# The second layer norm's result, rounded with tokens on partitions and turned as bf16 integers by DMA

**Profile.** The page is one execution under the profiler, slowest core; times in us unless marked ns, Lnnn a source line. Parts: engine busy times, 40 slices in busy tenths (PEclk is TensorE's granted clock), DMA queues, the critical chain, the costliest instruction groups (busy, mean ns, idle before and its releaser), DMA issues. The chain is left out here.

```text
span 1034.1 us, 17833 instructions
## 1 busy us (share of the span) xinstructions
PE 827.6 (80%) x5353; PEld 358.3 (35%) x5356; DVE 716.3 (69%) x2003; ACT 599.3 (58%) x844; POOL 243.0 (23%) x284
## 2 busy tenths in 40 slices
PE   7867559999899989999999727268889878659585
PEld 4533213333333333333332114134445434332253
DVE  3669948888888879888885034356466655348797
ACT  2432327666676656676667605138466755439885
POOL 2000001122112211122112211222333211117166
PEclk9877659999999999999999959569899988769899
DMA  6546241222222212211210044955777675412012
GB/s 225 162 151 194 60 144 46 80 66 65 88 81 70 64 57 68 78 55 49 86 42 23 32 149 121 168 135 140 203 209 201 188 195 175 151 35 95 1 66 98
DMA packets 82024, 111.45 MB, mean 108 GB/s; under 512 B 24709, under 2 KB 55690, under 8 KB 78858
## 3 DMA queue, kind: packets, MB, share of 16 engines
q1 hardware_dynamic: 77322, 101.88, 34.1%
q10 hardware_dynamic: 4608, 8.39, 2.3%
HBM read 66.51 MB, written 42.94 MB: 106 GB/s over the span
## 5 line engine op out<-in xcount | busy, mean ns | idle before, releaser
L851 ACT ACTIVATE sb_probs<-sb_st_ps 128x1024 f32<-128x1024 f32 (+3 forms) x384 | 290.4, 809 | 151.5 <-PE sb_st_ps L781 142.9
L675 DVE CUSTOM_DVE_ANT_0 sa_unused<-sa_mx_ps,sa_mask 128x512 bf16<-128x512 f32 (+3 forms) x512 | 222.2, 486 | 36.1 <-PE sa_mx_ps L657 30.4
L657 PE MATMUL sa_mx_ps<-sa_k_aug,sa_q_aug 96*128 96x512 bf16 (+3 forms) x768 | 212.4, 340 | 28.0 <-DVE sa_part_max L679 12.1
L781 PE MATMUL sb_st_ps<-sa_q_aug,sa_k_aug 98*128 98x512 bf16 (+3 forms) x768 | 187.8, 330 | 26.8 <-SPq L739 10.1
L888 POOL TENSOR_SCALAR_AFFINE_SELECT sb_probs<-sb_probs 128x512 f32<-128x512 f32 x128 | 81.5, 637 | 482.2 <-ACT sb_probs L851 482.0
L679 DVE TENSOR_REDUCE sa_part_max<-sa_mx_ps 128x1 f32<-128x512 f32 x256 | 164.6, 683 | 39.2 <-PE sa_mx_ps L657 37.6
L796 PE MATMUL sb_u_ps<-sb_probs,sa_v_aug 128*32 128x512 f32 (+3 forms) x1536 | 165.0, 503 | 0.1
L657 PEld LDWEIGHTS sa_mx_ps<-sa_k_aug,sa_q_aug 96*128 96x128 bf16 x768 | 69.9, 98 | 174.5 <-DVE sa_part_max L675 96.0
L1312 ACT ACTIVATE tl_probs<-tl_st_ps 77x1024 f32<-77x1024 f32 x64 | 64.9, 1015 | 79.8 <-PE tl_st_ps L1210 79.8
L781 PEld LDWEIGHTS sb_st_ps<-sa_q_aug,sa_k_aug 98*128 98x128 bf16 x768 | 61.5, 98 | 110.4 <-ACT sb_probs L851 55.3
L1170 PE MATMUL tl_w_ps<-tl_wo_f,tl_un_f 128*128 128x256 f32 x128 | 36.4, 441 | 48.6 <-POOL tl_un_f L1384 48.6
(11 more groups left out here) (150 smaller groups left out, 1061.8 us busy)
## 6 DMA issues: line engine op xcount, KB each, us to landing
u_self<-sb_u_sb ACTq DMA_DIRECT2D x32, 256.0 KB, 3.3
u_cross<-tl_u_sb SPq DMA_DIRECT2D x32, 256.0 KB, 4.5
q_parts<-pj_parts SPq DMA_DIRECT2D x8, 768.0 KB, 3.6
sa_q_aug<-q_parts SPq DMA_DIRECT2D x16, 384.0 KB
xq_parts<-tl_parts SPq DMA_DIRECT2D x8, 768.0 KB, 6.6
tl_q_aug<-xq_parts SPq DMA_DIRECT2D x16, 384.0 KB, 5.2
pj_xT<-in_xT SPq DMA_DIRECT2D x8, 512.0 KB, 4.3
sa_q_aug<-q_parts SPq DMA_DIRECT2D x16, 256.0 KB
```

The costliest lines, as they stand in the source:

```text
L657: mm = pe.matmul(self.mx_ps[:, f % NMAX, at:at + w], self.q_aug[0:ROWS, g, h, c * P:(c + 1) * P], self.k_aug[0:ROWS, g, k0:k0 + w], start= ...
L675: last = nc.vector.tensor_tensor_reduce(self.unused[:, off:off + w], scores_in, self.mask[:, TH - w:TH], 1.0, -3.0e38, ALU.add, ALU.max, s ...
L781: mm = pe.matmul(st_ps[:, x, y, 0:w], k_aug[0:ROWS + 2, g, kb * P:(kb + 1) * P], q_aug[0:ROWS + 2, g, 2 * x + y, half * TH + q0:half * TH ...
L851: nc.scalar.activation(probs[:, u % NBUF, 2 * x:2 * x + 2, 0:w], st_ps[:, x, :, 0:w], ACT.Exp, scale=QK_SCALE).then_inc(exp_done, 1)
```

**Timings so far.**

| | before |
|---|---|
| time, median of 3 runs | 1038.71 us (1038.38 to 1043.93) |
| the profiled execution: time | 1035.79 us |
| its span in the trace | 1034.1 us |
| PE busy | 827.6 us (80%) |
| DVE busy | 716.3 us (69%) |
| ACT busy | 599.3 us (58%) |
| POOL busy | 243.0 us (23%) |
| DMA moved | 111.45 MB |

**Reference program.**

```python
# x: (4, 1024, 256), context: (4, 77, 256)
x = layernorm(x + self_attention(x))             # 16 heads, causal
x = layernorm(x + cross_attention(x, context))   # the "second layer norm"
x = layernorm(x + ffn(x))

def quant_per_tensor(x):                         # one scale for the whole tensor
    scale = max(max(abs(x)), 1e-6) / 127
    return round(x / scale), scale
def qlinear(x, w, b):
    xq, sx = quant_per_tensor(x)
    wq, sw = quant_per_tensor(w)
    return (xq @ wq.T + b) * (sw * sx)
def ffn(x):
    h = gelu(qlinear(x, w1, b1))                 # 256 -> 1024
    return qlinear(h, w2, b2)                    # 1024 -> 256
```

**Modification.**

`tail` no longer turns the second layer norm's result; the tile `x2T` in SBUF and DRAM, its copies, its stores and its loads go. `ffn` takes the halves in their order, rounds `residual` itself, with tokens on partitions, into bf16 integers (`xi`), and SP turns each 128 x 128 block of these with a DMA transpose into `xTq`, eight for each half. The matmuls wait for the transposes. POOL and DVE share the rounding as before (two halves on DVE).

```diff
 # tail, PE
-                        if g == 2 and half(i - 3):
-                            transpose("t_g", i - 3, x)
 # tail, ACT
-            def take_transposed_g(n, c):
-                act.wait_ge(s["t_g"], 2 * n + c + 1)
-                need(act, x2T_stored[n % 2], 16 * (n // 2))
-                nc.scalar.activation(x2T[:, n % 2, c, :], w_ps[:, bank_of["t_g", n, c], :], ACT.Copy
-                                     ).then_inc(s["x2T_taken"], 1)
 # tail, SP
-                        if half(i - 3) and i - 3 < N - 2:
-                            store_x2(i - 3)
 # ffn
-    HALVES = [N - 2, N - 1] + list(range(N - 2))
+    HALVES = list(range(N))
+        xr = m.sb("xr", [P, 2, NT, D])
+        xi = m.sb("xi", [P, 2, NT, D], BF16)
 # ffn, SP
-            def load_x(p):
-                need(sp, x_q, p - 1)
-                sp.dma_start(xT[:, p % 2], x2T[HALVES[p]]).then_inc(x_in[p % 2], 16)
+            def turn_x(p):
+                sp.wait_ge(x_q, p + 1)
+                need(sp, mm1, (p - 1) * HC)
+                for c in range(KC):
+                    for k in range(NT):
+                        sp.dma_start_transpose(xTq[:, p % 2, c, k * P:(k + 1) * P],
+                                               xi[:, p % 2, k, c * P:(c + 1) * P]).then_inc(x_in[p % 2], 16)
...
-            for p in range(2, 4):
-                load_x(p)
+            for p in range(2):
+                turn_x(p)
...
-            for p in range(4, N):
-                load_x(p)
+            for p in range(2, N):
+                turn_x(p)
 # ffn, PE
-                pe.wait_ge(x_q, n + 1)
+                pe.wait_ge(x_in[n % 2], 16 * KC * NT * (n // 2 + 1))
 # ffn, POOL (halves 2 to 7)
-                pool.wait_ge(x_in[n % 2], 16 * (n // 2))
-                nc.gpsimd.tensor_scalar(xT[:, n % 2], xT[:, n % 2], inv[:, 0:1], MAGIC, ALU.mult,
+                nc.gpsimd.tensor_scalar(xr[:, n % 2], residual[:, HALVES[n]], inv[:, 0:1], MAGIC, ALU.mult,
                                         ALU.add).then_inc(x_round, 1)
-                pool.wait_ge(mm1, (n - 1) * HC)
+                pool.wait_ge(x_in[n % 2], 16 * KC * NT * (n // 2))
                 pool.wait_ge(x_round, n + 1)
-                nc.gpsimd.tensor_scalar(xTq[:, n % 2], xT[:, n % 2], MAGIC, None, ALU.subtract).then_inc(x_q, 1)
+                nc.gpsimd.tensor_scalar(xi[:, n % 2], xr[:, n % 2], MAGIC, None, ALU.subtract).then_inc(x_q, 1)
 # ffn, DVE (halves 0 and 1)
-                nc.vector.tensor_scalar(xT[:, n], xT[:, n], inv[:, 0:1], MAGIC, ALU.mult, ALU.add).then_inc(x_round, 1)
+                nc.vector.tensor_scalar(xr[:, n], residual[:, HALVES[n]], inv[:, 0:1], MAGIC, ALU.mult, ALU.add
+                                        ).then_inc(x_round, 1)
...
-                nc.vector.tensor_scalar(xTq[:, n], xT[:, n], MAGIC, None, ALU.subtract).then_inc(x_q, 1)
+                nc.vector.tensor_scalar(xi[:, n], xr[:, n], MAGIC, None, ALU.subtract).then_inc(x_q, 1)
```

More of the change, by code:

```diff
@@ L73, in program @@
         b2_parts=dram("b2_parts", [PARTS, D], BF16),
-        x2T=dram("x2T", [B, 2, P, KC, TH], F32),
     )
@@ L88, in program @@
         xmax = keep.enter_context(nc.sbuf_tensor("xmax", [P, 2 * B * NT], F32))
-        x2T = keep.enter_context(nc.sbuf_tensor("x2T_kept", [P, 2, KC, TH], F32))
         weights = dict(q=keep.enter_context(nc.sbuf_tensor("wq_int", [P, 2, KC * H], BF16)),
                        scale=keep.enter_context(nc.sbuf_tensor("w_scale", [P, 2], F32)))
-        tail(nc, keep, io, scratch, ident, residual, x2T, xv, xmax, weights, ctx_stored)
+        tail(nc, keep, io, scratch, ident, residual, xv, xmax, weights, ctx_stored)
         context.close()
-        ffn(nc, keep, io, scratch, ident, residual, x2T, xmax, weights, out)
+        ffn(nc, keep, io, scratch, ident, residual, xmax, weights, out)
 class Maker:
@@ L902, in scale_of, with tail @@
     nc.vector.tensor_scalar(scale, largest, MIN_RANGE, 1.0 / QP, ALU.max, ALU.mult).then_inc(done, 1)
-def tail(nc, keep, io, scratch, ident, residual, x2T, xv, xmax, weights, ctx_stored):
+def tail(nc, keep, io, scratch, ident, residual, xv, xmax, weights, ctx_stored):
     N = 2 * B
@@ L962, in tail @@
             "attn_g", "o_g", "y_g", "stats_g", "seen_g", "mv_g", "var_g", "mean_g", "rstd_g", "shift_g", "xn_g",
-            "t_g", "x2T_taken", "xmax_done",
+            "xmax_done",
             "w_max", "w_all_max", "w_scaled", "w_inverted", "w_round", "w_done")}
@@ L970, in tail @@
         sums_in = [m_.sem(f"sums_in{j}") for j in range(2)]
-        x2T_stored = [m_.sem(f"x2T_stored{j}") for j in range(2)]
         block = ctx.enter_context(nc.Block())
@@ L988, in tail @@
         inv_cross = scratch["inv_cross"].rearrange("b f x t -> (b f) x t")
-        x2T_dram = scratch["x2T"].rearrange("b f p c t -> (b f) p c t")
         banks = [("o_f", 0, 0), ("o_f", 0, 1), ("o_f", 1, 0), ("o_f", 1, 1), ("t_f", 0, 0), ("t_f", 0, 1),
@@ L998, in tail @@
                 banks += [("t_f", i + 3, c)] if half(i + 3) else []
-                banks += [("t_g", i - 3, c)] if half(i - 3) else []
             banks += [("o_f", i + 4, c) for c in range(2) if half(i + 4)]
@@ L1002, in tail @@
         bank_before = {x: banks[k - 2] if k >= 2 else None for k, x in enumerate(banks)}
-        bank_taken = {"o_f": s["y_f"], "t_f": s["xnT_f"], "q_f": s["q_taken"], "o_g": s["y_g"], "t_g": s["x2T_taken"]}
+        bank_taken = {"o_f": s["y_f"], "t_f": s["xnT_f"], "q_f": s["q_taken"], "o_g": s["y_g"]}
         @block.sync
@@ L1078, in load_g_inv @@
                     sp.dma_start(inv_g[:, c, :], heads(inv_cross, n, c)).then_inc(g_in[n % 2], 16)
-            def store_x2(n):
-                sp.wait_ge(s["x2T_taken"], 2 * n + 2)
-                sp.dma_start(x2T_dram[n], x2T[:, n % 2]).then_inc(x2T_stored[n % 2], 16)
             sp.dma_start(all_sums[:, :], scratch["u_self"].rearrange("b f g (h r) t -> (b f g h) r t", r=VW)[:, HD, :]
@@ L1147, in _ @@
                             load_q(i + 2, 0)
-                        if half(i - 3) and i - 3 < N - 2:
-                            store_x2(i - 3)
-            for j in range(2):
-                sp.wait_ge(x2T_stored[j], 16 * (N // 2 - 1))
         @block.tensor
@@ L1174, in transpose @@
             def transpose(name, n, c):
-                pe.wait_ge(s["xn_f"] if name == "t_f" else s["xn_g"], n + 1)
+                pe.wait_ge(s["xn_f"], n + 1)
                 t_ps = open_bank(name, n, c)
@@ L1364, in _ @@
                                 take_transposed_f(i + 3, x)
-                            if half(i - 3):
-                                take_transposed_g(i - 3, x)
                         if g == 3 and x == 1 and half(i - 2):
@@ L1559, in _, with ffn @@
                                                 ).then_inc(s["w_done"], 1)
-def ffn(nc, keep, io, scratch, ident, residual, xT, xmax, weights, out):
+def ffn(nc, keep, io, scratch, ident, residual, xmax, weights, out):
     N = 2 * B
     HH = HC // 2
-    HALVES = [N - 2, N - 1] + list(range(N - 2))
+    HALVES = list(range(N))
     with ExitStack() as ctx:
@@ L1607, in ffn @@
         block = ctx.enter_context(nc.Block())
-        x2T = scratch["x2T"].rearrange("b u p c t -> (b u) p c t")
         outv = out.rearrange("(n k p) d -> n p k d", k=NT, p=P)
```

**Effect.** New time over old: 1.0434, so slower.

| | before | after |
|---|---|---|
| median (4 runs each) | 1040.01 us (1038.38 to 1043.93) | 1086.35 us (1082.59 to 1087.82) |
| ratio, 95% interval | | 1.0434 [1.0393, 1.0476] |
| span of the profiled execution | 1034.1 us | 1086.1 us |
| PE busy | 827.6 us | 843.2 us |
| ACT busy | 599.3 us | 594.7 us |

The kernel is 4.3% slower, 46 us by the medians. First the page of the kernel after: the chain that ended last, by engine and by line, and the groups of the first product and of GELU (busy us, mean ns of one, then the idle time before them and what ended it).

A forecast was written before the change was run, and what follows sets the result against it. The prediction took a chain of waits at the tail's end, then ScalarE's GELU pace, as limits, with the DMA queue replacing ScalarE after the change. It summed 1038.7 + 30 - 3 = 1066 us, 8 times in 10 between 1033 and 1086 us.

The forecast's parts named there:

- the queue takes over from ScalarE's GELU: First feed-forward stage: the DMA queue, at 8.6 us per half against GELU's 5.4 us, sets the pace; 30 us lost.
- one transpose costs 1.08 us: Feed-forward halves: partly overlapping transposes each cost about the mean of 0.76 us issue and 1.4 us landing, 8.6 us per half.
- 1.4 us gained at the end of the attention tail: After the last row maxima: removing TensorE's turn and ScalarE's copies takes 1.4 us off the chain of waits.
- 3 us inside it: Inside the attention tail: removing turns, copies and stores saves an estimated 3 us over the six earlier halves.
- the way to the other side: Feed-forward stage: transposes of about 0.5 us fit under GELU, start about 3 us later, 1033 us; faster by over 0.5%: 0.19.

**Why the prediction was right in its direction and short in its size.**

The change slows the kernel because it sends 64 DMA transposes, one for each 128 x 128 block, through one DMA queue, and each holds that queue for 1.23 us, 1.27 us from start to start. With one transpose for each half of 512 tokens, 8 in all, the same data turned in the same way, the queue was held 1.24 us for each and the kernel took 1043.8 us instead of 1086.35 us. The forecast was 1066 us; the measured time lies at the upper end of the stated range, 1033 to 1086 us.

- Forecast: the queue takes over from ScalarE's GELU as what sets the first feed-forward stage. This held. GELU needs 5.4 us for a half, eight transposes take 10.2 us, and the queue has no pause between them; the stage grew from 49.0 us to 96.5 us. That it is the transposes and not the chain of waits around them is shown by the run with 64 plain copies of the same blocks and the same waits: 1049.9 us.
- Forecast: one transpose costs 1.08 us, the mean of a plain issue of several rows (0.76 us) and the landing of a 32 KB transfer (1.4 us). This is the step that failed, in its size: 1.27 us passed from one start to the next. The stage was forecast at 76.4 us from the first integers to the last GELU and took 92.2 us (930.74 to 1022.93), 15.8 us more. The seven halves behind the first took 73.5 us instead of 60.2 us (1.8 us of that is another pair of transfers in the queue), the first half landed 11.4 us after its integers instead of 10.0 us, and the last half's matmuls and GELUs took 7.3 us instead of 6.
  The mean was taken between two rows, neither of which is a transpose. Both lie above the 0.67 us up to which GELU would have hidden the transposes, and this gave the right direction; where between them the cost lies was a guess. The plain copies of the same blocks held the queue for 0.60 us each, half of what a transpose did. The Trainium skill, in "VectorE: DVE Perf Modes", The three transpose paths, lists 1309 ns for a 128 x 128 bf16 block by DMA. The 1.27 us from one start to the next in this trace are close to that.
- Forecast: 1.4 us gained at the end of the attention tail, and 3 us inside it. None of these 4.4 us shows in the times. The wait after the last row maximum did fall from 1.67 us to 0.28 us, but the tail took 330.3 us before and 330.4 us after; with the turns, copies and stores alone put back into the changed kernel it took 1085.59 us. The 3 us were a guess from one stretch in which TensorE was busy 18.63 of 20 us. Over 150 us of the tail TensorE was as busy without the turns as with them, at a lower granted clock (0.84 against 0.91); but with one transpose for each half, also without the turns, the clock was 0.90 and the tail 332.9 us, so the clock is not shown to be the reason. From the second layer norm of the first half to that of the last, the tail took 155.8 and 157.9 us in the two traces with turns and 157.3 to 158.5 us in the three without. That is one trace for each kernel, and the tail's part ahead of it, the same code in all five, varied from 166.1 to 170.7 us. Why no gain shows was not settled.
- The two misses point the same way: 15.8 us in the stage and the 4.4 us that do not show are together about the 20 us between the forecast of 1066 us and the 1086.35 us measured.
- Forecast as the way to the other side: transposes that take the queue about 0.5 us each, hidden under GELU but for a start about 3 us later, and 1033 us. Turning eight blocks with one instruction brings the queue to 1.24 / 8 = 0.16 us a block, and the later start was there nearly as told (2.5 us); without the tail's gain this came to 1043.8 us, a ratio to before of 1.0032 [0.9994, 1.0070], which is no measurable change.

**What to carry to other kernels.**

Before work is moved from an engine to DMA instructions, count the instructions of a stage, multiply by what one holds its queue, and set that against the stage's pace: 8 x 1.27 us against 5.4 us decides this change. If the queue loses, make each instruction larger before giving the idea up; writing the data in the order that one large transpose wants gave back 42.6 us here. The Trainium skill gives the same advice for many small transfers in "DMA: Bandwidth & Descriptors", Rules for kernel authors: coalesce them into one large transfer, since small ones pay mostly overhead. The run with one transpose for each half agrees: 8 instructions took 1043.8 us, 64 took 1086.35 us.

**What the hardware showed that was not expected.**

- A DMA transpose of 128 x 1024 bf16 elements held the issuing queue as long as one of 128 x 128 (1.24 us and 1.23 us), and landed 0.4 us later (2.7 us and 2.3 us).
- A plain copy of a 128 x 128 bf16 block from SBUF to SBUF held the queue for 0.60 us, and the kernel with 64 of them in place of the transposes took 1049.9 us, 10 us more than before; 6.3 us of this is the later first GELU.
- Between the last packets TensorE waited 4.3 us each time, and the matmuls of 512 columns of this stage took 631 ns in the median instead of 379 ns. The granted clock from 964 to 1024 us was 0.67, a mean over time at both of its levels (1.2 GHz, which counts as 0.5, and 2.4 GHz); before, where TensorE had no such waits, it was 0.99 from 930 to 972 us. This cost the stage little, since TensorE was waiting for the queue anyway.
